# Cross-attention and linear layer: which PSUM banks take the transposed probabilities

### What does this kernel compute?

```python
def _L0_xattn_ref(text, features, Wq, bq, Wk, bk):
    Q = jnp.einsum('btx,dx->btd', text, Wq) + bq
    K = jnp.einsum('bpx,dx->bpd', features, Wk) + bk
    scores = jnp.einsum('btd,bpd->btp', Q, K) * scale
    attn = jax.nn.softmax(scores, axis=-1)
    return jnp.einsum('btp,bpd->btd', attn, features)

def _L0_ffn_ref(x, sign, scale):
    return jnp.einsum('bsi,io->bso', x, sign) * jax.nn.softplus(scale)

x = x + _L0_xattn_ref(_layernorm(x), ctx_4096, Wq, bq, Wk, bk)
x = x + _L0_ffn_ref(_layernorm(x), sign, scale)
```

### What was edited?

The three groups get other banks. Group 0 goes to `bank_b`, group 1 to the first bank of `scores`, group 2 to the second. The readers in `probs_copy` follow. In `transpose_probs` the waits for `q_copied` and `result_ready` are gone; group 0 waits for the first exponential as before, groups 1 and 2 wait for all three, since every exponential reads all four banks of `scores`. The wait for `result_ready` moves to `attend`, ahead of its third group: it keeps the next step's transposes of x from writing `bank_a` before `finish` has read it. Nothing else differs; no instruction on data is added or removed.

```diff
             def probs_copy(p, g):
-                bank = (bank_c, bank_a, bank_b)[g]
+                bank = (bank_b[:, :], scores[:, 0, :], scores[:, 1, :])[g]
                 act.wait_ge(probsT_full, p * GROUPS + g + 1)
...
             def transpose_probs(p):
                 for g in range(GROUPS):
-                    bank = (bank_c, bank_a, bank_b)[g]
-                    pe.wait_ge(exp_ready, p * GROUPS + g + 1)
-                    if g == 0 and not is_last(p):
-                        pe.wait_ge(q_copied, p + 2)
-                    if g == 1 and not is_first(p):
-                        pe.wait_ge(result_ready, p)
+                    bank = (bank_b[:, :], scores[:, 0, :], scores[:, 1, :])[g]
+
+                    pe.wait_ge(exp_ready, p * GROUPS + (1 if g == 0 else GROUPS))
                     for k in range(KPG):
                         mm = pe.transpose(bank[0:Q, k * R:(k + 1) * R], probs[0:R, KPG * g + k, 0:Q], ident[0:R, 0:R])
                     mm.then_inc(probsT_full, 1)
...
                 for g in range(GROUPS):
                     pe.wait_ge(probsT_copied, p * GROUPS + g + 1)
+                    if g == GROUPS - 1 and not is_first(p):
+
+                        pe.wait_ge(result_ready, p)
                     for k in range(KPG * g, KPG * (g + 1)):
```

### What did one profiled run look like?

How to read it: one execution, slowest core, us unless ns; L and a number is a source line. 1 busy time by engine, 2 the same in 40 slices (tenths; PEclk the granted TensorE clock), 3 DMA queues, 4 the chain that set the end, 5 groups by cost and what they waited for, 6 DMA issues and landing times.

```text
span 562.3 us, 14419 instructions
## 1 busy us (share of the span) xinstructions
PE 526.7 (94%) x6014; PEld 296.9 (53%) x6014; DVE 399.8 (71%) x658; ACT 120.2 (21%) x248; POOL 25.6 (5%) x75
## 2 busy tenths in 40 slices
PE   7966799999999999999999999999999999999996
PEld 7444436455464646455464646455464646365444
DVE  1249767878777777878777777888777777887622
ACT  0130502204050402204050402204050402213030
POOL 1000000000000000000000000000000000000000
PEclk7896999999999999999999999999999999999999
DMA  8906465481918366381918365381918366480000
GB/s 289 409 23 272 195 255 229 152 349 35 424 56 339 141 248 248 145 352 39 425 49 346 134 254 242 150 347 49 422 42 354 126 266 233 168 313 17 19 17 16
DMA packets 21683, 115.15 MB, mean 205 GB/s; under 512 B 3231, under 2 KB 3231, under 8 KB 9119
## 3 DMA queue, kind: packets, MB, share of 16 engines
q1 hardware_dynamic: 21660, 114.81, 52.3%
HBM read 111.13 MB, written 3.67 MB: 204 GB/s over the span
## 4 chain that ended last, share of the span: by engine, by line
PE 83%; DVE 10%; issue 3%; ACT 2%; DMA 1%; SPq 0%; POOLq 0%; POOL 0%; ACTq 0%
PE scores L637 32%; PE attended L621 30%; PE bank_c L598 11%; DVE qT L418 3%; PE scores L678 2%; DVE result L469 2%; DVE qT L405 2%; PE bank_a L611 2%; ACT xnT L308 2%; PE bank_a L583 2%; PE attended L666 1%; PE bank_b L611 1%; DVE qT L414 1%; PE bank_c L670 1%; DMA bkc<-in_L_xattn_bk 1%
## 5 line engine op out<-in xcount | busy, mean ns | idle before, releaser
L372 DVE STREAM_TRANSPOSE turned<-keys 128x768 f32<-128x768 f32 x256 | 235.5, 954 | 57.1 <-PE scores L637 53.6
L637 PE MATMUL scores<-turned,qT 32*56 32x384 f32 (+1 forms) x4096 | 178.3, 485 | 7.8 <-DVE turned L372 7.8
L621 PE MATMUL attended<-keys,probsT 125*56 125x512 f32 x768 | 169.8, 598 | 1.4 <-ACT probsT L308 1.4
L637 PEld LDWEIGHTS scores<-turned,qT 32*56 32x56 f32 x4096 | 94.3, 126 | 93.7 <-issue 44.5
L621 PEld LDWEIGHTS attended<-keys,probsT 125*56 125x56 f32 x768 | 51.5, 131 | 107.4 <-issue 104.2
L308 ACT ACTIVATE xnT<-bank_a 128x480 f32<-128x480 f32 x16 | 9.1, 571 | 322.3 <-PE bank_a L583 322.3
L598 PE MATMUL bank_c<-xnT,wqk 128*128 128x112 f32 x512 | 61.2, 278 | 4.9 <-ACT xnT L308 4.9
L598 PEld LDWEIGHTS bank_c<-xnT,wqk 128*128 128x128 f32 x512 | 58.4, 192 | 8.4 <-ACT xnT L308 7.5
L308 ACT ACTIVATE qT<-qT 32x448 f32<-32x448 f32 x64 | 36.8, 575 | 21.2 <-DVE qT L405 20.0
L423 DVE TENSOR_REDUCE gmax<-scores 120x4 f32<-120x1536 f32 x16 | 28.1, 1758 | 17.7 <-PE scores L637 17.7
L324 ACT ACTIVATE probs<-scores,ebias 120x512 f32<-120x512 f32 x48 | 32.4, 684 | 13.2 <-DVE ebias L430 13.2
(11 more groups left out here) (79 smaller groups left out, 328.0 us busy)
## 6 DMA issues: line engine op xcount, KB each, us to landing
keys<-in_ctx SPq DMA_DIRECT2D x95, 1024.0 KB, 8.0
x_norm<-in_x SPq DMA_DIRECT2D x32, 112.0 KB
x_res<-in_x SPq DMA_DIRECT2D x32, 112.0 KB
out<-result SPq DMA_DIRECT2D x32, 112.0 KB
keys<-in_L_xattn_Wk SPq DMA_DIRECT2D x1, 1024.0 KB, 4.9
keys<-in_L_xattn_Wq SPq DMA_DIRECT2D x1, 1024.0 KB, 8.3
keys<-in_L_ffn_sign SPq DMA_DIRECT2D x1, 1024.0 KB, 22.8
keys<-in_ctx SPq DMA_DIRECT2D x1, 896.0 KB
```

The costliest lines, as they stand in the source:

```text
L372: nc.vector.transpose(turned[:, j % SLOTS, :, :, :].rearrange("p b k c -> p (b k) c"), keys[par][:, :, :, QUAD * j:QUAD * (j + 1)].rearran ...
L621: mm = pe.matmul(attended[b * HALF:b * HALF + T, :], probsT[0:Q, k, b * HALF:b * HALF + T], keys[par][0:Q, b, k, :], start=(k == 0), stop= ...
L637: mm = pe.matmul(columns[b * HALF:b * HALF + T, :, 0:n], qT[rows, (j - i) % QUADS, j // QUADS, b, :], turned[rows, j % SLOTS, b, :, 0:n], ...
```

### How fast was the old version?

| | |
|---|---|
| median of three runs | 560.33 us (560.27 to 561.71) |
| profiled execution, time | 564.06 us |
| profiled execution, span from first to last instruction | 562.3 us |
| setup, up to the first score matmul | 46.5 us |
| step 0 | 34.56 us |
| steps 1 and 2 | 31.91 and 32.11 us |
| steps 3 to 14 | 31.47 to 31.57 us each |
| step 15 and the tail behind it | 27.56 and 11.11 us |
| TensorE (matmul) busy | 526.7 us, 94% |
| VectorE busy | 399.8 us, 71% |
| ScalarE busy | 120.2 us, 21% |
| DMA, mean rate | 205 GB/s |

### Faster or slower?

Run time went down by 2.6%.

| | before | after |
|---|---|---|
| median, four executions each | 561.02 us (560.27 to 562.24) | 546.58 us (545.54 to 547.56) |
| ratio, 95% interval | | 0.9741 (0.9715 to 0.9767) |
| profiled execution: time, span | 564.06, 562.3 us | 547.56, 545.8 us |
| step 7 | 31.56 us | 30.46 us |
| step 15 | 27.56 us | 27.04 us |

The change makes the kernel faster by 14.4 us between the medians. Between the two profiled executions it is 16.5 us. The prediction took both for the same 16.1 us. The difference between these two numbers is what it did not explain, and the experiments go after it.

The account below looks back on a forecast made before the run. TensorE was taken to set the pace, pausing for VectorE's `finish` before the second transpose group; 14 x 1.11 + 0.53 = 16.1 us off the median 560.33 gave 544.2 us, range 542 to 548.

Parts of the forecast that it names:

- The wait that ends last: Middle steps, group 1's transposes: without the wait for VectorE's `finish`, `attend` starts 1.11 us earlier, 15.5 us for 14 steps.
- The size per step: TensorE, middle steps: starts 0.43, 0.43 and 0.53 us apart from group 0 to `attend`, so 1.11 us gained a step.
- The rival that counted only the idle rows: TensorE's transposes: only the idle time of 12.9 us comes back, giving 547.4 us; chance 0.10.
- What is late next: Before `attend`: TensorE's stream is last by 0.14 us; ScalarE's copy of group 0 would cap the gain at 1.25 us a step.
- The moved wait: In `attend`, ahead of the third group: the result is there 7.0 us before it is asked for, so nothing is paid.
- Step 15: Last step, without queries: the last exponential holds group 1 slightly; gain taken as 0.53 us.
- PSUM: Rival: transposes slowed beside `finish` and ScalarE's copy; at twice their time 3.4 us slower, 563.7 us; chance 0.04.
- The clock in step 0: Rival: the fall to the lower clock, some 1.7 us, is spared or added: 542.5 or 545.9 us; chance 0.08 either way.
- Group 0 would be earlier, `attend` not: nothing: Step 0, wait for the queries taken from group 0: `attend` still waits for ScalarE's first copy, so no gain.
- It has been paid already: Step 0: the clock fall's cost of some 1.7 us in `attend` is already in the time before the change.
- the sum: Whole kernel: 14 x 1.11 + 0.53 = 16.1 us gained; 548.0 us for the profiled execution.
- I take the same 16.1 us from the median: Whole kernel: the gain worked out on the profiled execution is subtracted from the median, 560.33 - 16.1 = 544.2 us.

Follow-up runs that it names:

- a late `finish`: Changed kernel with VectorE's `finish` moved behind three of the next step's turns: 545.84 us, 0.9735 of the kernel before.
- ScalarE's copies first: Changed kernel with ScalarE's three copies of probabilities ahead of its spreading of the queries, in step 0 alone: 542.15 us, 0.9665 of the kernel before.
- before, dummy matmuls: Kernel before, with matmuls of unused product in step 0: three ahead of the transposes of probabilities, six behind them: 561.96 us, 0.9992 of the kernel before.
- after, dummy matmuls: Changed kernel with ten matmuls of unused product on TensorE in step 0, between the transposes of probabilities and `attend`: 546.18 us.

### Why was the prediction right, and where it was not?

*The wait that ends last.* Right: the wait for the result was the whole gain of the middle steps, as the run with the wait put back shows (16.0 us between the two profiled executions, 16.1 forecast), and only group 1's bank mattered.

*The size per step.* Right: 0.43, 0.43 and 0.53 us between starts were forecast, `attend` 1.39 us behind group 0, and that is what the changed kernel has. The rival that counted only the idle rows, 12.9 us, was wrong for the reason given: the distance of starts is what matters. By the Trainium skill, "Perfetto Trace Analysis", section "Tensor Engine Instruction (MATMUL, LD_WEIGHTS)", the ends are estimates; here group 0 shows 0.59 us and group 1 starts 0.43 behind its start.

*What is late next.* Right in kind: TensorE's own stream, with ScalarE's copy 0.19 us ahead of it where 0.14 was forecast. VectorE's wait shrank to 2.19 us, 2.2 forecast.

*The moved wait.* Right: the run with the wait ahead of the first group and the one with a late `finish` show the cover from both sides.

*Step 15.* Right: 0.52 us, 0.53 forecast; the exponentials hold group 1 there, which starts 0.54 us behind group 0 (522.56 and 523.10 in the timeline) in place of 0.43.

*PSUM.* Right: twelve transposes beside `finish` and ScalarE's copy keep their 0.43 us a group, and `finish` its 0.75. TensorE's rows in the table of waits have no new entry.

*The clock in step 0.* Wrong. "Group 0 would be earlier, `attend` not: nothing" is the step that failed, together with "It has been paid already". `attend` does start where it did (68.94 us in place of 68.91), and between the two profiled executions, which both have the fall, the sum holds: 548.0 us was forecast for that execution and 547.56 measured. What failed is "I take the same 16.1 us from the median". I took one execution's fall for every execution's, although the median stood 3.73 us below that execution; some 1.7 of that is the fall, and its long setup (last section) is another part. So the forecast median of 544.2 is 2.4 us too low. The traces show the fall in all five profiled executions with the joined pause and in one of the two with the split one, and as dummy matmuls gain nothing in the kernel before, it had been the rarer case there. It costs 1.2 to 1.5 us here by the traces, 1.2 by the means (546.63 against 545.43). The case was among the rivals, with 545.9 us and a chance of 0.08 for both signs, too small. Taken over all executions the sum closes within their spread: 36 of the kernel before have a mean of 561.56 us, nine of the changed kernel 546.63, which is 14.9 us, and the steps' 16.2 less the clock's 1.2 are 15.0. The forecast went from three executions with a median of 560.33, and that start was too low by about a microsecond as well, which took the forecast median down further.

### What carries over to other kernels?

Where a shared PSUM bank ties the busiest engine to another engine's queue, look for a bank whose last reader is done by then; the wait it frees can move to where its count has long been there. Size the gain by the distances between starts in a stretch that runs free, not by the idle time shown. Taking a wait out also moves work within stages where that work is not late: there it may only join two pauses into one, and here a slower clock came with it, at 1.4 to 1.8 us in `attend`. And take the gain from a profiled execution over to the median only after asking what that execution had that others may not have.

### What was not expected of the hardware?

A pause of 2.39 us ahead of `attend` in step 0 was followed by 1.2 GHz in all five profiled executions that have it in full (`attend` 11.94 to 12.21 us in place of 10.44 to 10.51), while nearly the same idle time in two parts (0.81 and 1.36 us, transposes between them) was followed by it in one of two. That is few executions, and what decides between them is open. From the end of the queries to `attend` both forms last the same 3.70 us (65.21 to 68.91 before, 65.24 to 68.94 after) and hold the same twelve transposes; only their place in that stretch differs. So that the joining itself brings the fall is not shown, only that the two came together.

The larger spread lies in the setup. There TensorE's small matmuls for the bias run at a clock that differs from execution to execution: it is 0.50 of full speed from about 8 to 18 us in the profiled execution of the changed kernel, from 10 to 16.5 us in the one with the wait ahead of the first group, and from 11 to 14 us in the one with ScalarE's copies first. The chain shows what that makes of the times, in the same three and in this order:

```profile
7.18 6.39 PE attended L666 x32
46.49 3.77 PE scores L637 x35
```

```profile
7.26 4.62 PE attended L665 x32
44.95 5.33 PE scores L636 x53
```

```profile
7.21 3.92 PE attended L670 x32
43.23 6.78 PE scores L641 x88
```

The same 32 matmuls take 6.39, 4.62 or 3.92 us, the large ones behind them differ as well, and the first scores start at 46.49, 44.95 or 43.23: steps as large as those between the executions of one kernel. So a difference of 1 us between two versions of this kernel has to be read from the same stage in their traces, or from many executions. With the setup left out, the profiled executions compare like this (us):

| | first scores start | `attend` of step 0 | first scores to last instruction |
|---|---|---|---|
| before | 46.47 | 12.12 | 515.8 |
| wait put back | 46.52 | 12.21 | 515.3 |
| before, dummy matmuls | 46.54 | 10.51 | 513.7 |
| after | 46.49 | 12.21 | 499.3 |
| after, once more | 46.47 | 12.21 | 499.5 |
| after, dummy matmuls | 46.42 | 10.51 | 498.1 |
| only group 1 moved | 46.50 | 10.51 | 498.0 |
| wait ahead of the first group | 44.95 | 12.21 | 500.0 |
| `finish` late | 44.90 | 11.94 | 499.0 |
| ScalarE's copies first | 43.23 | 10.44 | 495.0 |
